# A causal attention loop in a transformer block: the scores of tile t+1 are issued ahead of the value products of tile t

### Which function is being tuned?

```python
def attn(x, Wq, Wk, Wv, Wo):
    q, k, v = x @ Wq, x @ Wk, x @ Wv
    scores = einsum('bsd,btd->bst', q, k)
    scores = where(causal_mask, -max, scores)
    a = softmax(scores * 1024 ** -0.5)
    return einsum('bst,btv->bsv', a, v) @ Wo

x = x + layernorm(attn(layernorm(x), Wq, Wk, Wv, Wo))
x = x + layernorm(ffn(layernorm(x), qweights, scales, biases, lora_a, lora_b, ...))
```

### Which lines change?

The loop over key tiles runs one pass more. In each pass the load, the scores, the exponential and the mask of tile `tt` are emitted first, and then the row sums and value products of the tile of the pass before, kept in `pend`. The last pass emits only the latter. Buffers (2 score buffers, 4 of `expT`, 4 of values) and all instructions are the same; their order in TensorE's list differs.

```diff
-                    for tt in range(n_tt):
+                    pend = None
+                    for tt in range(n_tt + 1):
+                        if tt < n_tt:
...
+                            t_score_last = tmm
...
+                            tex = emit("s", lambda e, pa=pa, ea=ea: e.activation(
+                                out=ea, in_=pa, func=AF.Exp, scale=0.03125),
+                                (tmm, exp_rd[esl]))
+                            pS_rd[psl] = tex
...
+                            cur = (tt, ea, va, tmask or tex, tv, vsl, esl)
+                        else:
+                            cur = None
+                        if pend is not None:
+                            ptt, ea, va, tconsume, tv, vsl, esl = pend
+                            trs = emit("t", lambda e, ea=ea, ptt=ptt, n_tt=n_tt:
                                        e.matmul(
...
+                                pRS_ap, onesc[:], ea,
+                                start=(ptt == 0), stop=(ptt == n_tt - 1)),
+                                (tconsume, t_onesc) + ((pRS_rd,) if ptt == 0 else ()))
...
+                                    tav = emit("t", lambda e, ea=ea, ss=ss, dv=dv,
+                                               va=va, ptt=ptt, n_tt=n_tt: e.matmul(
+                                        pAVs[ss][:, dv * 512:(dv + 1) * 512],
+                                        ea[:, ss * 128:(ss + 1) * 128],
+                                        va[:, dv * 512:(dv + 1) * 512],
+                                        start=(ptt == 0), stop=(ptt == n_tt - 1)),
+                                        dep)
+                            t_av_last = tav
+                            vb_rd[vsl] = tav
+                            exp_rd[esl] = tav
+                        pend = cur
```

More of the change, by code:

```diff
@@ L375, in build @@
                     t_av_last = None
-                    for tt in range(n_tt):
[L377 to L388, removed]
-                                       e.matmul(
[L390 to L430, removed]
@@ new lines, in build @@
+                    pend = None
+                    for tt in range(n_tt + 1):
+                        if tt < n_tt:
+                            vsl = vb_ctr[0] % 4
+                            vb_ctr[0] += 1
+                            va = vbuf[:, vsl * 1024:(vsl + 1) * 1024]
+                            tv = emit("g", lambda e, tt=tt, va=va: e.dma_start(
+                                out=va, in_=vs_h[tt * 128:(tt + 1) * 128, :]),
+                                spill_final + (vb_rd[vsl],), dmach="gv%d" % vsl)
+                            psl = tt % 2
+                            pa = pS[:, psl * 512: psl * 512 + 256]
+                            dep0 = tuple(q_toks) + (pS_rd[psl], kT_done[0])
+                            tmm = None
+                            for m in range(NJ):
+                                tmm = emit("t", lambda e, m=m, tt=tt, c=c, pa=pa,
+                                           qsl=qsl: e.matmul(
+                                    pa,
+                                    kT[:, m * S + tt * 128: m * S + (tt + 1) * 128],
+                                    qbuf[:, qsl * NJ * 256 + m * 256: qsl * NJ * 256 + (m + 1) * 256],
+                                    start=(m == 0), stop=(m == NJ - 1)),
+                                    dep0 if m == 0 else ())
+                            t_score_last = tmm
+                            esl = tt % 4
+                            ea = expT[:, esl * 256:(esl + 1) * 256]
+                            tex = emit("s", lambda e, pa=pa, ea=ea: e.activation(
+                                out=ea, in_=pa, func=AF.Exp, scale=0.03125),
+                                (tmm, exp_rd[esl]))
+                            pS_rd[psl] = tex
+                            tmask = None
+                            if tt >= 2 * c:
+                                kk = tt - 2 * c
+                                cs = 128 - 128 * kk
+                                tmask = emit("v", lambda e, ea=ea, cs=cs:
+                                             e.tensor_tensor(
+                                    out=ea, in0=ea, in1=cmask[:, cs:cs + 256],
+                                    op=ALU.mult), (tex, t_cm))
+                            cur = (tt, ea, va, tmask or tex, tv, vsl, esl)
[4 more added lines that the diff above has]
+                            trs = emit("t", lambda e, ea=ea, ptt=ptt, n_tt=n_tt:
+                                       e.matmul(
+                                pRS_ap, onesc[:], ea,
+                                start=(ptt == 0), stop=(ptt == n_tt - 1)),
+                                (tconsume, t_onesc) + ((pRS_rd,) if ptt == 0 else ()))
+                            t_rs_last = trs
+                            tav = None
+                            for ss in range(2):
+                                for dv in range(2):
+                                    dep = (tconsume, tv)
+                                    if ptt == 0:
+                                        dep = dep + (pAV_rd[ss],)
+                                    tav = emit("t", lambda e, ea=ea, ss=ss, dv=dv,
[9 more added lines that the diff above has]
+                        pend = cur
```

### Where does the old version spend its time?

The page is one execution under the profiler, slowest core; times in us unless marked ns, Lnnn a source line. Parts: engine busy times, 40 slices in busy tenths (PEclk is TensorE's granted clock), DMA queues, the critical chain, the costliest instruction groups (busy, mean ns, idle before and its releaser), DMA issues.

```text
span 5284.0 us, 39307 instructions; the slowest of 8 cores (5257.8 to 5284.0 us)
## 1 busy us (share of the span) xinstructions
PE 2768.4 (52%) x12112; PEld 1139.2 (22%) x12112; DVE 1083.5 (21%) x2064; ACT 1614.0 (31%) x3121; POOL 217.7 (4%) x404
## 2 busy tenths in 40 slices
PE   1248763445545555553221265656666555746564
PEld 0023321212223333331110022212222222212221
DVE  1110001121111111112221223223222232322322
ACT  4432222232222222222221233333333343333333
POOL 0000110001001111110000000000000000000000
PEclk9999996667778888786555587777777776767677
DMA  1111212222222222221221001010010101010100
GB/s 57 52 52 52 86 47 99 72 70 74 64 81 80 80 80 81 79 76 62 73 73 34 28 12 44 20 44 20 12 40 12 52 12 52 12 48 17 44 20 28
DMA packets 129701, 270.18 MB, mean 51 GB/s; under 512 B 29718, under 2 KB 70934, under 8 KB 129500
## 3 DMA queue, kind: packets, MB, share of 16 engines
q1 hardware_dynamic: 74460, 137.62, 8.4%
q0 software_dynamic: 32000, 104.88, 6.0%
q10 hardware_dynamic: 23040, 25.18, 1.3%
HBM read 208.89 MB, written 58.72 MB: 51 GB/s over the span
## 4 chain that ended last, share of the span: by engine, by line
PE 41%; ACT 22%; issue 14%; DVE 13%; DMA 8%; ACTq 1%; SPq 1%; DVEq 1%; POOLq 0%; POOL 0%
PE PB L838 7%; PE PB L389 5%; PE PB L422 5%; DVE stp L119 3%; PE PB L768 3%; ACT L134 3%; ACT sqd L121 2%; DVE zbuf L788 2%; ACT gT L815 2%; PE PB L231 2%; PE PB L810 2%; PE PB L632 2%; ACT expT L398 2%; ACT wT L638 2%; PE PB L483 2%
## 5 line engine op out<-in xcount | busy, mean ns | idle before, releaser
L768 PE MATMUL PB<-wT,hTb 128*128 128x512 bf16 x1536 | 448.8, 445 | 149.6 <-DVE zbuf L794 129.9
L838 PE MATMUL PB<-gT,wT 128*128 128x512 bf16 x1536 | 386.1, 397 | 22.4 <-ACT raT L827 22.4
L810 PE MATMUL PB<-ident,g_sb 128*128 128x128 bf16 x768 | 118.5, 294 | 461.5 <-ACT g_sb L801 323.1
L121 ACT ACTIVATE sqd<-PB 128x1024 bf16<-128x1024 f32 x160 | 162.4, 1015 | 597.7 <-DVE stp L119 424.5
L389 PE MATMUL PB<-qbuf,kT 128*128 128x256 bf16 x2176 | 313.0, 292 | 30.2 <-DMA qbuf<-qTs 30.2
L119 DVE TENSOR_REDUCE stp<-PB 128x1 f32<-128x1024 f32 x160 | 195.3, 1221 | 527.3 <-PE PB L483 262.0
L398 ACT ACTIVATE expT<-PB 128x256 bf16<-128x256 f32 x272 | 104.2, 383 | 648.1 <-PE PB L389 647.9
L422 PE MATMUL PB<-vbuf,expT 128*128 128x512 bf16 x1088 | 301.3, 402 | 0.1
L855 DVE TENSOR_TENSOR hTf<-PB,hTf 128x512 f32<-128x512 f32 x192 | 132.8, 692 | 797.0 <-PE PB L850 795.0
L389 PEld LDWEIGHTS PB<-qbuf,kT 128*128 128x128 bf16 x2176 | 226.8, 105 | 128.3 <-issue 42.8
L768 PEld LDWEIGHTS PB<-wT,hTb 128*128 128x128 bf16 x1536 | 151.3, 108 | 431.6 <-issue 330.4
(11 more groups left out here) (100 smaller groups left out, 3500.7 us busy)
## 6 DMA issues: line engine op xcount, KB each, us to landing
vbuf<-vs POOLq DMA_DIRECT2D x272, 256.0 KB, 2.8
qwt<-qw SPq DMA_DIRECT2D x48, 512.0 KB, 3.5
xtile<-x SPq DMA_DIRECT2D x32, 512.0 KB, 3.7
x_res<-x SPq DMA_DIRECT2D x32, 512.0 KB, 4.8
x2s<-x_sb ACTq DMA_DIRECT2D x32, 512.0 KB, 4.9
x2res<-x2s SPq DMA_DIRECT2D x32, 512.0 KB, 3.8
out<-x2res POOLq DMA_DIRECT2D x32, 512.0 KB, 3.0
gmb<-gm SPq DMA_DIRECT2D x24, 512.0 KB, 3.7
```

The costliest lines, as they stand in the source:

```text
L121: t2 = emit("s", lambda e: e.activation(out=sqd[:, 0:W], in_=src_ap, func=AF.Square, accum_out=sq_ap), deps + war + (t1,))
L768: pY=pY: e.matmul(pY[:, oc * 512:(oc + 1) * 512], hTb[:, j * 512 + ssi * 128: j * 512 + (ssi + 1) * 128], wT[:, l1 * NJ * 1024 + j * 1024 ...
L810: ttr = emit("t", lambda e, j=j, ssi=ssi: e.transpose(pTc[:, ssi * 128:(ssi + 1) * 128], g_sb[:, ssi * 1024 + j * 128: ssi * 1024 + (j + 1 ...
L838: tmm = emit("t", lambda e, j=j, oo=oo, l2=l2, zsl=zsl: e.matmul(pZ[:, zsl * 512:(zsl + 1) * 512], wT[:, l2 * NJ * 1024 + j * 1024 + oo * 128:
```

### How long did it take before?

| what | value |
|---|---|
| median of 3 runs | 5284.73 us (5280.19 to 5341.97) |
| the profiled execution's own time | 5285.59 us |
| its span on the slowest core | 5284.0 us |
| TensorE matmuls busy | 2768.4 us (52%) |
| ScalarE busy | 1614.0 us (31%) |
| VectorE busy | 1083.5 us (21%) |
| mean granted TensorE clock, core 1 | 0.757 |

### What was predicted before the run?

TensorE together with its wait for the exponential or mask bounds the key-tile loop; 204.5 us of wait plus 46 us of drain, less some 15 us, gives 235 us gained: 5050 us, range 5025 to 5095 us.

### Faster or slower?

New time over old: 0.9558, so faster.

| | before | after |
|---|---|---|
| median | 5282.73 us (10 runs) | 5056.47 us (9 runs) |
| ratio after / before | | 0.9558, 95% interval 0.9531 to 0.9585 |
| span of the profiled execution's slowest core | 5284.0 us (core 1) | 5054.9 us (core 0) |
| mean granted clock, that core | 0.757 | 0.755 |

The kernel became 4.4% faster, 226 us by the medians. Some executions were lengthened by a lower clock on one die (0.81 for part of the time where a profile holds one), above all on the chips of the experiments; the ratios leave them out, and where a profile holds such a die its rows are taken from a core of the other.

A forecast was written before the change was run, and what follows sets the result against it.

The forecast's parts named there:

- The sum: Whole kernel: 204.5 us of waits plus 46 us of drain, less some 15 us, gives 235 us gained and 5050 us.
- 204.5 us of idle time: Key-tile loop: TensorE stands still after each tile's scores for the exponential or mask, over 272 tiles; nearly all should go.
- drained scores: Key-tile loop: the scores' end drains in the open, some 0.17 us a tile, 46 us over 272 tiles, and goes too.
- 1.95 us a tile without the wait: Late chunk, row sum to row sum: 0.20 + 0.88 + 0.87 = 1.95 us instead of 2.74 us.
- the first and last tiles and the starts at half clock: Each chunk's first and last tiles and half-clock starts: some 15 us taken off the gain.
- denser matmuls lose clock: Key-tile loop: at 1.2 GHz a tile takes 3.9 us, the time ends near 5550 us; chance 0.02 for slower.
- The value transfers: Key-tile loop: needed every 1.95 us, landing in 2.8 us with four buffers; queues a third busy at 96 GB/s leave room.
- The parts outside the loops: Everything outside the key-tile loop: keeps its times.

### Why was the prediction right, and which of its sizes were off?

The main cause of the gain is that TensorE no longer stands still while ScalarE and VectorE make the exponential and the mask of the tile that it wants next. That idle time was 204.5 us over 272 tiles and is 4.0 us. With the old order kept, and the row sums and value products reading the exponential of two tiles earlier (so that they sum other tiles, but have nothing to wait for), the kernel took 5053.44 us, 0.954 of the old one's time on its chip; the changed kernel took 5056.47 us, 0.956. A second exponential per tile lengthened the 16 loops over key tiles from 816.8 to 884.2 us in the old kernel and only from 577.2 to 582.0 us in the changed one. So the wait was on the path before, and it is off the path now.

**The sum.** The prediction took 204.5 us of idle time and 46 us of drained scores (the ends of the scores, in which nothing else ran), less 15 us for the first and last tiles of a chunk and the starts at half clock: 235 us, 5050 us. The loops gave 239.6 us, the whole kernel 226 us. The cause was foreseen; that the total came within 7 us is in part luck, since two sizes were off in opposite ways.

**The step that was mis-sized: 1.95 us a tile without the wait.** It measured 2.04 us, over 256 steps 23 us less gain. The prediction put the time from the scores to the row sum at 0.87 us, by the distance from the value products to the scores, where the next weight load has 128 columns. It measured 0.97 us. The row sum's weights are one column of ones, and their load started 0.01 us before its matmul (2011.98 and 2011.99) and not well ahead of it; before, the wait hid this. With 128 columns of ones in its place a tile took 1.84 us and the loops 528.4 us. With the waits of the row sum and the value products put on the next tile's scores instead, the tile stayed at 2.04 us and the loops at 577.8 us, so it was not the waits.

The Trainium skill's page "TensorE: Matmul & The Clock Gate" (Part 2, Step-by-step) says that TensorE's queue pulls weight loads ahead of running matmuls. The traces agree where loads of 128 columns follow each other (0.21 us ahead at the scores), and not for the one-column load, nor for the load right behind it (0.01 us each). Why a one-column load differs is open.

**The term with the wrong sign: the first and last tiles and the starts at half clock.** The prediction took 15 us off for them together. Of the 250 us of idle time and drain, the mis-sized tile leaves 227 us; the loops gave 239.6 us, so this term came out at about +12 us. In it the starts at half clock gave about 34 us, worked out from steps between row sums: 21 steps of over 4 us, 93.3 us in all, took 44.9 us, where full clock alone would have saved 14.7 us. Chunks still begin at 0.50, but TensorE is busier there (3.80 us of the first 4 us instead of 2.10 us), and the granted clock rises after about 4 us and not 7 us (three chunks had stayed slow for three steps). What remains, some 20 us the other way, falls to the first and last tiles, where the prediction did expect a loss: from a chunk's first scores to its first row sum it is 3.81 us before and 3.82 us after, though a wait of 1.90 us went. That share is only the remainder.

Filler matmuls in the old kernel's first three waits of each chunk, which shorten no wait, cut 15 us from its loops (802.1 instead of 816.8 us); for the whole kernel the ratio of 0.9978 (0.9927 to 1.0028) does not separate that from nothing. So it is shown, in the loops, that busier starts bring the full clock sooner; the 34 us are worked out and not shown.

The same page of the Trainium skill (Part 1, What's actually happening) says that the slow clock is the default and that activity releases it, with 1.2 and 2.4 GHz as the two levels; the windows agree, 0.50 at a chunk's start and 1.00 behind it.

**The rival: denser matmuls lose clock.** The prediction gave 5550 us for the case that the fuller loop runs at 1.2 GHz. It did not happen: TensorE was 19.68 us of 20 us busy at a granted clock of 1.00 in the new loop, and the seven other cores held 1.00 in the same stretch.

The same page of the Trainium skill warns of a lower clock for dense matmuls on three or more cores of a die (Part 1, Seeing it yourself); the profile after, with all eight cores in the loop, does not show it.

**The value transfers.** The prediction held that the queues had room for a transfer every 1.95 us. They moved 125 GB/s in the new loop instead of 96, landing in 2.9 us against 2.8 us, and TensorE waited 0.2 us for them in all.

**The parts outside the loops.** They were to keep their times and grew by 10 us in sum, 5.3 us of it between the loops (754.9 to 760.2 us). That growth is not the new order's alone: with the old order and no fresh exponential to wait for it was 762.4 us, with 128 columns of ones 760.7 us, but with the new order and a second exponential per tile 757.3 us, within the 753.6 to 758.2 us of the eight cores before. What causes it was not tried.

### What carries over to other kernels?

When an engine waits in every turn of a loop for another engine's answer to what it has just made, give it the next turn's independent work first; the gain is the idle time ahead of the waiting line plus the drain that stood in the open with it. Read what remains from the spacing of starts in a place that has the same neighbours as the new order will have, weight loads included, since a wait can hide a cost that the new order shows. And look at the granted clock at the start of each burst: here filling the waits there also shortened the time at half clock.

### What did the runs show that was not expected?

A row sum with one column of ones as weights costs TensorE more than one with 128 columns, though it loads less: 0.97 + 0.20 us from the scores' start to the value products' against 0.87 + 0.11 us, and 49 us over the loops (577.8 us with one column, 528.4 us with 128), in a kernel where the wait was already gone.

Two activations of 128 x 256 behind each other on ScalarE start 0.28 us apart while each shows 0.38 us, so one more lengthened TensorE's wait by 0.28 us (0.62 to 0.90 us).
